# Weights laid out at launch, the deviation of branch outputs on ScalarE, and new orders in a four-part transformer stack

**Profile.** One profiled execution on the slowest core, in us unless ns is written; L12 is line 12 of the kernel. 1 busy time (PEld: TensorE's weight loads), 2 busy tenths in 40 slices (PEclk: granted clock), 3 DMA queues, 4 the chain that ended last, 5 costly groups with the idle time before them and its releaser, 6 DMA issues.

```text
span 550.1 us, 9313 instructions
## 1 busy us (share of the span) xinstructions
PE 484.6 (88%) x3046; PEld 319.1 (58%) x3046; DVE 425.5 (77%) x1015; ACT 348.2 (63%) x713; POOL 225.4 (41%) x380
## 2 busy tenths in 40 slices
...
GB/s 228 198 2 0 1 59 70 101 31 155 69 113 97 79 25 129 41 149 115 79 131 95 19 133 38 121 146 76 114 95 38 42 54 99 110 120 76 20 1 76
DMA packets 143869, 46.03 MB, mean 84 GB/s; under 512 B 138066, under 2 KB 140516, under 8 KB 143844
## 3 DMA queue, kind: packets, MB, share of 16 engines
...
HBM read 7.95 MB, written 4.19 MB: 22 GB/s over the span
## 4 chain that ended last, share of the span: by engine, by line
PE 49%; DVE 24%; ACT 11%; issue 7%; DMA 5%; POOL 2%; SPq 0%; POOLq 0%; DVEq 0%; ACTq 0%
PE ps_S L693 18%; PE ps_T L693 11%; PE ps_T L820 5%; PE ps_F L693 4%; DVE nmax L1506 4%; PE ps_T L824 3%; PE ps_F L761 3%; ACT r L1094 2%; DVE xn_f L1375 2%; DMA pT<-p_part 2%; DVE p_part L1491 2%; DVE r L1533 2%; PE ps_T L741 2%; DVE st_l L1346 2%; ACT pr L1084 2%
## 5 line engine op out<-in xcount | busy, mean ns | idle before, releaser
L693 PE MATMUL ps_S<-xT_a,gT 128*128 128x512 f16 x384 | 87.4, 379 | 2.6 <-ACT pr L1044 2.5
L693 PE MATMUL ps_S<-xT_b,t_fc 128*128 128x512 f16 x256 | 65.8, 379 | 7.4 <-ACT pr L1084 5.3
L693 PEld LDWEIGHTS ps_S<-xT_a,gT 128*128 128x128 f16 x384 | 36.3, 98 | 48.0 <-ACT pr L1044 7.2
L820 PE MATMUL ps_T<-vv,pT 128*128 128x256 f16 x512 | 61.3, 273 | 2.8 <-DVE xb L1392 2.5
L693 PE MATMUL ps_T<-t_pr,r 128*128 128x256 f16 x512 | 57.2, 273 | 0.3
L820 PEld LDWEIGHTS ps_T<-vv,pT 128*128 128x128 f16 x512 | 49.5, 98 | 13.3 <-DVE xb L1392 3.6
L693 PEld LDWEIGHTS ps_T<-t_pr,r 128*128 128x128 f16 x512 | 49.8, 98 | 7.9 <-DVE r L1533 1.1
L1044 ACT ACTIVATE pr<-ps_S,nmax,c_qk 128x1024 f32<-128x1024 f32 x32 | 38.4, 1201 | 18.6 <-DVE nmax L1509 16.3
L693 PEld LDWEIGHTS ps_S<-xT_b,t_fc 128*128 128x128 f16 x256 | 23.8, 97 | 38.4 <-ACT pr L1084 7.3
L1590 POOL TENSOR_TENSOR ve_ay<-power_ay,eps_ay 128x2 f32<-128x2 f32 x16 | 7.6, 477 | 92.3 <-ACT xn_b L966 92.3
L1506 DVE TENSOR_REDUCE nmax<-ps_S 128x1 f32<-128x1024 f32 x32 | 39.0, 1218 | 6.0 <-PE ps_S L693 5.8
...
## 6 DMA issues: line engine op xcount, KB each, us to landing
...
pT<-p_part SPq DMA_TRANSPOSE x64, 3.3
xT_f<-xn_f SPq DMA_TRANSPOSE x32, 3.1
...
```

The costliest lines, as they stand in the source:

```text
L693: last = pe.matmul(dst, lhsT, rhs, start=(n == 0), stop=(n == len(terms) - 1))
L820: pe.matmul(out, pT[:, j % 2, HI, q, :], vv[:, r, q, :], start=(q == 0 and r == HI), stop=False)
```

**Starting point.**

| | us |
|---|---|
| median of 3 runs | 549.65 (549.1 to 550.86) |
| the profiled execution's own time | 551.93 |
| its span in the profile | 550.1 |
| PE busy | 484.6 (88%) |
| DVE busy | 425.5 (77%) |
| ACT busy | 348.2 (63%) |
| POOL busy | 225.4 (41%) |
| chain that ended last: PE, DVE, ACT | 49%, 24%, 11% |
| HBM read | 7.95 MB |

**Computes.**

```python
def _layernorm(x, axis=-1, eps=1e-05):
    m = jnp.mean(x, axis=axis, keepdims=True)
    v = jnp.var(x, axis=axis, keepdims=True)
    return (x - m) / jnp.sqrt(v + eps)
...
    x = x + _layernorm(_L0_attn_ref(_layernorm(x, axis=-1), ...), axis=-1)
    x = x + _layernorm(_L0_ffn_ref(_layernorm(x, axis=-1), ...), axis=-1)
    x = x + _layernorm(_L1_attn_ref(_layernorm(x, axis=-1), ...), axis=-1)
    x = x + _layernorm(_L1_ffn_ref(_layernorm(x, axis=-1), ...), axis=-1)
```

**Change tried.** The weights reach the kernel in eight contiguous float32 arrays, built on the host, already transposed and permuted where the kernel did it before, and each is loaded by one DMA of SyncE's queue. Three of TensorE's steps (wo_T, rank_T, o_T) and the transposes inside lin and qk_v go, VectorE's o_perm goes, and `lin` adds `W` on VectorE. The 1/sqrt of the three branch outputs l0, f0 and a is made by ln and exp on ScalarE, in steps of their own (`_yrs`). The fourth, and those ahead of the branches, stay on GpSimd. The warm-up steps are out of PE's list, and all lists are reordered.

```diff
 PE_FIRST = steps("""
-    ssm_T.0 wo_T.0 l0_warm.0 rank_T.0 lin.0 qk_v.0 o_T.0 l0_proj.0 u_T.0 l0_proj.1 l0_warm.1 l0_warm.2 v_T.0
-    big_T.0 l0_warm.3 u_fast.0 big_B.0 fc_T.0 fc_T.1 pr_T.0 l0_warm.4 pr_T.1 pr_scales.0 u_sum.0 l0_out.0
-    l0_out.1 h_T.0 l0_out.2 l0_warm.5 l0_warm.6 l0_out.3 l0_warm.7 f0_out.0 f0_out.1 f0_out.2 h_B.0 l0_warm.8
-    l0_warm.9 f0_out.3 G.0 G.1 V.0 V.1
+    ssm_T.0 lin.0 l0_proj.0 l0_proj.1 qk.0 u_T.0 v_T.0 big_T.0 u_fast.0 l0_out.0 l0_out.1 big_B.0 l0_out.2
+    fc_T.0 l0_out.3 fc_T.1 pr_T.0 f0_out.0 pr_T.1 pr_scales.0 f0_out.1 u_sum.0 f0_out.2 f0_out.3 h_T.0 h_B.0 G.0
+    G.1 V.0 V.1
 """)
...
 SP_FIRST = steps("""
-    w_ssm.0 w_o.0 w_low.0 w_v.0 w_fc.0 w_qk.0 l0_tr.0 l0_tr.1 l0_tr.2 l0_tr.3 w_pr.0 f0_tr.0 f0_tr.1 f0_tr.2
-    f0_tr.3 a_tr.0 a_tr.1 a_tr.2 a_tr.3 load.0
+    w_ssm.0 w_pr.0 w_small.0 w_fc.0 l0_tr.0 l0_tr.1 l0_tr.2 w_wo.0 l0_tr.3 w_lin.0 w_vo.0 w_qk.0 f0_tr.0 f0_tr.1
+    f0_tr.2 f0_tr.3 a_tr.0 a_tr.1 a_tr.2 a_tr.3 load.0
 """)
...
+                for step_, o, i, s in (("w_ssm", m_in[:, :], ssm, "ssm"), ("w_wo", wo_ssm[:, :], wo_rows, "wo"),
+                                       ("w_small", s_in[:, :], small, "small"), ("w_lin", n_lin, lin, "lin"),
+                                       ("w_qk", xb[:, 0:4, :], qk, "qk"), ("w_vo", xb[:, 4:8, :], vo, "vo"),
+                                       ("w_fc", n_fc, fc, "fc"), ("w_pr", n_pr, pr_w, "pr")):
+                    if step == step_:
+                        sp.dma_start(o, i).then_inc(w_loaded[s], 16)
...
                 if step == "lin":
 
+                    pe.wait_ge(w_loaded["small"], 16)
                     bank = prep_bank(s)
-                    pe.wait_ge(prep_ev, PREP.index(("rank_T", 0)) + 1)
                     for k in range(KD):
-                        for o in range(KD):
-                            dst = bank[:, 0, k * D + o * P:k * D + (o + 1) * P]
-                            pe.matmul(dst, n_lin[:, o, k * P:(k + 1) * P], ident[:, :], start=True, stop=False)
-                            last = pe.matmul(dst, vrT[:, k * P:(k + 1) * P], cT[:, o * P:(o + 1) * P], start=False,
-                                             stop=True)
+                        last = pe.matmul(bank[:, 0, k * D:(k + 1) * D], vrT[:, k * P:(k + 1) * P], cT[:, :],
+                                         start=True, stop=True)
...
-                if step == "l0_warm":
-                    if j == 0:
-                        pe.wait_ge(ones_ready, 1)
-                    for i in range(8):
-                        pe.matmul(ps_T[:, 0, P:512], ones_row[:, :], ones_row[:, 0:1].broadcast_to([65, 384]),
-                                  start=True, stop=True)
...
+            def rstd(b, kind, j):
+
+                act.wait_ge(power_ready[kind], b * 4 + j + 1)
+                act.activation(tiles(ve[kind], kind, j), tiles(power[kind], kind, j), ACT.Ln,
+                               bias=eps.get(kind, ln_eps)[:, 0:1]).then_inc(var_ready[kind], 1)
+                act.wait_ge(var_ready[kind], b * 4 + j + 1)
+                act.activation(tiles(rs[kind], kind, j), tiles(ve[kind], kind, j), ACT.Exp, scale=-0.5) \
+                   .then_inc(rstd_ready[kind], 1)
...
+                if step in ("l0_yrs", "f0_yrs", "a_yrs"):
+                    rstd(b, step[:-4] + "y", j)
...
-                if step == "o_perm":
-                    dve.wait_ge(w_loaded["o"], 16)
-                    for e in range(KD):
-                        for i in range(2):
-                            last = dve.tensor_copy(o_perm[:, e, i * P:(i + 1) * P].rearrange("p (c q) -> p c q", c=2),
-                                                   n_o[:, e, :].rearrange("p (q j c) -> p j c q", j=2, c=2)[:, i])
-                        last.then_inc(o_ready, 1)
...
-                if step in ("l0_ystat", "f0_ystat"):
-                    rstd(b, step[:2] + "y", j)
...
-                if step in ("a_ystat", "f1_ystat"):
+                if step == "f1_ystat":
                     rstd(b, step[:-6] + "y", j)
...
+def laid_out(i):
...
+    lin = rows(i["L0_ffn_W"].T)
+    qk = np.concatenate([rows(i["L1_attn_wq"]), rows(i["L1_attn_wk"])], axis=1)
+    o = i["L1_attn_wo"].T.reshape(64, 2, 2, 256).transpose(2, 0, 1, 3).reshape(P, 2, 256)
+    vo = np.concatenate([rows(i["L1_attn_wv"].T), o], axis=1)
```

More of the change, by code:

```diff
@@ L52 @@
 ACT_FIRST = steps("""
[L53 to L56, removed]
+    l0_hi.0 l0_hi.1 ssm_T.0 pr_sums.0 w_hi.0 l0_hi.2 l0_hi.3 fc_sums.0 l0_proj.0 lin.0 l0_proj.1 abs.0
@@ L57 @@
+    softplus_A.0 exp.0 ln.0 qk.0 ct.0 wo_scale.0 dA.0 u_T.0 v_T.0 l0_out.0 l0_yrs.0 l0_out.1 w_hi.1 l0_out.2
+    l0_yrs.1 l0_yrs.2 f0_hi.0 u_fast.0 l0_out.3 l0_yrs.3 fc_T.0 w_hi.2 f0_hi.1 fc_T.1 f0_hi.2 pr_T.0 w_hi.3
+    f0_hi.3 pr_T.1 f0_out.0 pr_scales.0 f0_yrs.0 f0_out.1 f0_yrs.1 f0_out.2 f0_yrs.2 a_hi.0 f0_out.3 u_sum.0
+    a_hi.1 w_hi.4 f0_yrs.3 a_hi.2 a_hi.3 G.0 G.1 V.0 V.1
 """)
 ACT_STEPS = steps("""
-    scores.0 p_hi.0 l0_hi.0 scores.1 l0_hi.1 p_hi.1 scores.2 l0_hi.2 pv.0 p_hi.2 l0_hi.3 scores.3 pv.1 p_hi.3
@@ L60 @@
[L60 to L64, removed]
+    scores.0 p_hi.0 scores.1 l0_hi.0 l0_hi.1 p_hi.1 l0_hi.2 scores.2 p_hi.2 pv.0 l0_hi.3 scores.3 pv.1 p_hi.3
@@ new lines @@
+    l0_proj.0 scores.4 p_hi.4 l0_proj.1 abs.0 exp.0 ln.0 wo.0 a_yrs.0 dA.0 pv.2 ct.0 scores.5 p_hi.5 scores.6
+    pv.3 p_hi.6 pv.4 f1_hi.0 wo.1 a_yrs.1 scores.7 p_hi.7 pv.5 l0_out.0 l0_yrs.0 l0_out.1 l0_yrs.1 f1_hi.1 wo.2
+    f0_hi.0 a_yrs.2 l0_out.2 l0_yrs.2 l0_out.3 f0_hi.1 l0_yrs.3 pv.6 pv.7 f0_hi.2 low.0 f1_hi.2 wo.3 f0_out.0
+    a_yrs.3 f0_out.1 f0_yrs.0 f0_hi.3 fc.0 f1_hi.3 sq.0 f0_yrs.1 sq_hi.0 fc.1 f0_out.2 fc.2 f0_yrs.2 low.1 sq.2
+    f0_out.3 sq_hi.1 f0_yrs.3 fc.3 sq_hi.2 fc.4 a_hi.0 sq_hi.3 fc.5 sq.4 sq_hi.4 fc.6 sq_hi.5 fc.7 sq.6 sq_hi.6
@@ L65 @@
+    sq_hi.7 a_hi.1 a_hi.2 a_hi.3 f1_norm_y.0 G.0 f1_norm_y.1 G.1 V.0 f1_norm_y.2 V.1 f1_norm_y.3
 """)
 ACT_LAST = steps("""
[L67 to L70, removed]
+    scores.0 p_hi.0 scores.1 p_hi.1 scores.2 p_hi.2 scores.3 pv.0 scores.4 pv.1 p_hi.3 p_hi.4 wo.0 scores.5
@@ L71 @@
+    a_yrs.0 pv.2 p_hi.5 f1_hi.0 scores.6 p_hi.6 pv.3 scores.7 pv.4 wo.1 a_yrs.1 pv.5 p_hi.7 f1_hi.1 wo.2 a_yrs.2
+    pv.6 f1_hi.2 pv.7 low.0 wo.3 a_yrs.3 f1_hi.3 fc.0 fc.1 sq.0 sq_hi.0 fc.2 low.1 sq_hi.1 sq.2 fc.3 sq_hi.2
+    fc.4 sq_hi.3 fc.5 sq.4 sq_hi.4 fc.6 sq_hi.5 fc.7 sq.6 sq_hi.6 sq_hi.7 f1_norm_y.0 f1_norm_y.1 f1_norm_y.2
+    f1_norm_y.3
 """)
 DVE_FIRST = steps("""
-    l0_stat.0 l0_stat.1 l0_stat.2 ssm_norm.0 l0_lo.0 take.0 l0_stat.3 A_coef.0 l0_lo.1 wo_center.0 l0_lo.2
-    w_lo.0 l0_lo.3 o_perm.0 v_norm.0 b_center.0 fc_scale.0 u_gate.0 lin_center.0 o_center.0 biggest.0 fc_sign.0
@@ L75 @@
[L75 to L78, removed]
+    l0_stat.0 l0_stat.1 ssm_norm.0 l0_stat.2 take.0 l0_lo.0 l0_lo.1 l0_stat.3 v_norm.0 l0_lo.2 w_lo.0 l0_lo.3
@@ new lines @@
+    b_center.0 pr_scale.0 o_center.0 lin_center.0 A_coef.0 delta.0 cum.0 biggest.0 fc_scale.0 num.0 rden.0
+    u_gate.0 z.0 wo_center.0 s.0 w.0 big_diag.0 xs.0 fc_sign.0 l0_res.0 f0_stat.0 scales.0 l0_res.1 f0_lo.0
+    pr_sign.0 f0_stat.1 l0_res.2 f0_stat.2 w_lo.1 l0_res.3 f0_lo.1 f0_stat.3 f0_lo.2 u_parts.0 f0_lo.3 f0_res.0
+    a_stat.0 w_lo.2 f0_res.1 w_lo.3 a_stat.1 f0_res.2 a_lo.0 v_parts.0 a_stat.2 f0_res.3 h_bound.0 a_stat.3
+    h_one.0 a_lo.1 a_lo.2 a_lo.3 w_lo.4 h_scale.0 G.0 G.1 V.0 V.1
@@ L79 @@
 """)
 DVE_STEPS = steps("""
[L81 to L85, removed]
@@ L86 @@
-    f0_res.0 f0_lo.2 f0_stat.3 f1_lo.3 a_stat.0 f0_lo.3 sq_lo.0 f0_res.1 a_stat.1 low.1 f0_res.2 sq_lo.1 sq_lo.2
-    a_lo.0 a_stat.2 sq_lo.3 sq_lo.4 a_lo.1 sq_lo.5 f0_res.3 proj.0 sq_lo.6 sq_lo.7 a_stat.3 proj.1 a_lo.2 a_lo.3
-    f1_ystat.0 f1_ystat.1 proj.2 proj.3 f1_ystat.2 G.0 G.1 f1_ystat.3 V.0 V.1
+    l0_stat.0 scores.0 scores.1 l0_stat.1 p_lo.0 l0_stat.2 rinv.0 rinv.1 scores.2 p_lo.1 l0_lo.0 l0_lo.1
+    l0_stat.3 scores.3 l0_lo.2 pv.0 l0_lo.3 p_lo.2 scores.4 p_lo.3 pv.1 p_lo.4 rinv.2 scores.5 rinv.3 delta.0
@@ new lines @@
+    rinv.4 cum.0 a_res.0 num.0 scores.6 pv.2 f1_stat.0 rden.0 p_lo.5 z.0 rinv.5 pv.3 s.0 pv.4 w.0 scores.7 xs.0
+    a_res.1 p_lo.6 f1_stat.1 pv.5 p_lo.7 l0_res.0 f0_stat.0 f1_lo.0 l0_res.1 rinv.6 f0_stat.1 rinv.7 f0_lo.0
+    a_res.2 f1_lo.1 l0_res.2 f1_stat.2 f0_stat.2 f0_lo.1 pv.6 l0_res.3 pv.7 f0_lo.2 low.0 f0_stat.3 a_res.3
+    f1_stat.3 f1_lo.2 f0_res.0 f0_lo.3 f1_lo.3 f0_res.1 sq_lo.0 a_stat.0 low.1 a_stat.1 f0_res.2 sq_lo.1
+    f0_res.3 sq_lo.2 a_stat.2 sq_lo.3 a_stat.3 sq_lo.4 a_lo.0 sq_lo.5 proj.0 sq_lo.6 sq_lo.7 a_lo.1 a_lo.2
@@ L89 @@
+    proj.1 a_lo.3 proj.2 f1_ystat.0 proj.3 f1_ystat.1 f1_ystat.2 G.0 f1_ystat.3 G.1 V.0 V.1
 """)
 DVE_LAST = steps("""
-    scores.0 scores.1 rinv.0 p_lo.0 scores.2 rinv.1 scores.3 p_lo.1 pv.0 p_lo.2 pv.1 scores.4 rinv.2 scores.5
-    rinv.3 p_lo.3 a_res.0 p_lo.4 p_lo.5 rinv.4 rinv.5 pv.2 scores.6 pv.3 f1_stat.0 pv.4 p_lo.6 f1_lo.0 scores.7
```

(91 more changed lines are left out.)

165 lines of the change are left out of this document (61 added, 104 removed).

**Forecast.** The prediction took a serial PE and DVE chain to bound the front and PE the loop. Its sum was 549.65 - 10 - 5 - 4 + 2 + 2 = about 535 us, range 521 to 546.

**Outcome.** Change in run time: -2.3%.

| | before | after |
|---|---|---|
| median, us | 549.48 (549.1 to 550.86) | 536.59 (535.88 to 538.64) |
| span of the profiled execution, us | 550.1 | 534.9 |
| first product of G, us from the start | 98.9 | 85.3 |
| span behind it, us | 451.2 | 449.6 |
| ACT busy, us | 348.2 | 369.3 |

The ratio is 0.9767 (95% interval 0.9735 to 0.9799): 12.9 us of median less. The predicted 535 us and its range hold.

The account below looks back on a forecast made before the run.

Parts of the forecast that it names:

- The bound: Whole kernel: one serial chain through PE and DVE before scores start; in the loop PE bounds, busy 135.29 of 145 us.
- The warm-ups, 10 us: Front: three stretches of warm-up matmuls on the chain, 10.24 us together, bought no TensorE clock; removing them takes 10 us off.
- The weights' layout, 5 us: Front: weights arriving transposed shrink lin and qk_v, some 8 us of PE work; estimated gain 5 us.
- ScalarE's ln and exp, 4 us gained and part of 2 lost: Loop: deviations leave GpSimd for ScalarE, gaining 1 us per batch, 4 in all; 2 us charged for stalls and new orders.
- New orders, charged as a possible loss: All lists: new orders may fit worse; charged within the same 2 us as ScalarE's stalls.
- A later clock while G and V run, 2 us: Around G and V: without warm-ups TensorE may reach its full clock later, costing 2 us.

**Why the prediction was right, and where its parts were not.**

The forecast was 535 us and 536.6 was measured, but the sum held because its errors cancelled, and that is luck. The warm-ups, with the clock that their absence was to cost, were put 6.4 us too high (8 forecast, 1.6 measured); the ScalarE move with the new orders was put 2.6 us too low and the layout 1.3 us. The last 0.5 us are the kernel before, 549.65 us in the sum and 549.1 beside the experiments. Steps, in the order of the sum:

- **The bound.** It said that a serial chain sets the front and TensorE the loop. That is right: G of batch 0 starts 13.6 us earlier (98.9 to 85.3 us), the span behind it is shorter by only 1.6 us, and in the loop TensorE is busy 136.6 of 145 us.
- **The warm-ups, 10 us.** This step failed. The 10.24 us of warm-up matmuls on the chain were taken as fully won; with the warm-ups alone out the kernel took 547.5 us against 549.1, 1.6 us less, and G started 3.9 us earlier. The chain of waits names one path; a second one, from the residual through its norm and a transposing DMA of 3.1 us, ran beside it and took over: TensorE's waits for that DMA in the front rose from 0.3 to 6.6 us. That they bought no clock is true of one stretch only: from 60 to 80 us they had 0.50 of it, and without them the stretch had 0.64. From 80 to 90 us the clock was 1.00 with them and 0.74 without, and f0's last fourteen products took 1.71 and 3.16 us. The Trainium skill, in TensorE: Matmul & The Clock Gate, section "What's actually happening", names just two clock levels, half and full; the rows agree, since short stretches show 0.50 and 1.00.
- **The weights' layout, 5 us.** The size was near: with the new arrays and the smaller preparation, all else equal, 541.2 us against 547.5, 6.3 us. The working had one reading wrong. It let the 3.63 us on TensorE behind `lin` shrink, but those are the eight products of q and k, which stay (3.78 us with the new arrays); `lin` itself went from 5.8 to 2.1 us. The four largest weight maxima on VectorE start 5.5 us earlier, at 24.4 us against 29.9.
- **ScalarE's ln and exp, 4 us gained and part of 2 lost.** This step failed. A passage became shorter as forecast (0.30 and 0.20 us in place of 0.2 and 0.7 and a change of engine), but in the lists of before the move cost 5.6 us (541.2 to 546.8). ScalarE went from 11% to 18% of the chain, and VectorE waited 13.4 us instead of 8.6 for its squares. That points at what stands behind the new steps in ScalarE's list; which wait holds the 5.6 us was not shown.
- **New orders, charged as a possible loss.** Wrong in sign. On the kernel with ScalarE's deviations the new orders of the loop and the last batch gave 4.4 us (546.8 to 542.4) and those of the front 5.8 us (to 536.6). Without that move they gave nothing in the runs made: the new front order with GpSimd's deviations and the old loop took 542.8 us, against 541.2 in the old order and within its spread, and all new orders with GpSimd's deviations took 577.3 and, with a better GpSimd list, 567.9 us. Both GpSimd lists were written for the test, so how much of that loss is theirs stays open.
- **A later clock while G and V run, 2 us.** Not seen: from G's first product the half clock lasted some 5 us in the kernel before and 4 us in the kernel after.

The main cause of the 12.9 us is the smaller preparation of the weights, 6.3 us; then ScalarE's deviations together with orders made for them, 4.6 us (541.2 to 536.6, medians from two sets of runs), of which neither gained anything alone where it was tried; then the warm-ups, 1.6 us. These add up to 12.5. The ratios to the kernel before give 7.5, 3.5 and 1.9 us, the same order. How the 6.3 us divide between fewer TensorE steps, the permutation that VectorE no longer makes, larger loads, and ScalarE's queue that no longer issues any was not separated.

The marks inside the front carry less than the medians. Two kernels with the same front, which differ in GpSimd's loop list alone, started G at 90.8 and 86.8 us, as TensorE had 0.54 and 0.97 of its clock from 65 to 80 us. The profiled execution of the kernel after had the full clock for those products. So of the 13.6 us by which G starts earlier, up to some 4, as an estimate from these two, may be the clock of the executions that were compared; what decides it there is open.

The Trainium skill, in ScalarE: Activation LUTs, section "Table sets: the hidden batching unit", says that one set holds both exp and ln, so that alternating them needs one load. The trace agrees; the kernel after has a single table load, as the one before has:

```profile
L808 ACT ACT_TABLE_LOAD x1 | 1.3, 1283 | 0.7 <-PEq L1603 0.7
```
